# Attention with an exact low part: three of eight bf16 parts on ScalarE, a ring of four, evacuations apart, first value product three steps behind

### Which function is being tuned?

```python
xn = layernorm(x)                                  # x: (4, 4096, 1024)
qkv = xn @ qkv_w.T + qkv_b                         # 16 heads of 64
attn = softmax(q @ k.T * 64**-0.5) @ v             # all 4096 keys per query
out = x + attn @ proj_w.T + proj_b \
        + mean over the two routed experts of (gelu(xn @ W1[e] + b1[e]) @ W2[e] + b2[e])
```

### What does the change do?

Steps with i % 8 in (2, 3, 6) take `phi` on ScalarE, the other five of eight by the cast on VectorE. The ring of `p32` has four buffers in place of three, and `pv_hi` runs three steps behind the scores in place of two. ScalarE evacuates the sums after step 4 of the next block, as before, and the half of the result after step 7; the join moves from step 5 to step 8, and the work after two heads by six steps. VectorE works step by step in place of in pairs. The sums' round trip through DRAM moves from GpSimd's queue to SyncE's.

```diff
@@ -26,10 +26,26 @@
 SPH = NQB * NKP
 NBLK = H * NQB
 G = 4
-LA = 2
+LA = 3
 LB = 4
 PRING = 8
+XRING = 4
 NPC = 64
+
+
+def phi_by_act(i):
+
+    return i % 8 in (2, 3, 6)
+
+
+def count(pick, i):
+
+    full, rest = divmod(i + 1, 8)
+    return full * sum(pick(j) for j in range(8)) + sum(pick(j) for j in range(rest))
+
+
+def cast_by_dve(i):
+    return not phi_by_act(i)
 
 
 def chunk_tiles(c):
@@ -194,7 +210,7 @@
         qab = [sb(f"qab{i}", 8 + 32 * i, [128, NQ], BF) for i in range(2)]
         qcd = [sb(f"qcd{i}", 12 + 32 * i, [128, NQ], BF) for i in range(2)]
         vh = [sb(f"vh{i}", 16 + 32 * i, [128, 32, 128], BF) for i in range(2)]
-        p32 = [sb(f"p32{i}", o, [128, 1024], F32) for i, o in enumerate((24, 28, 56))]
+        p32 = [sb(f"p32{i}", o, [128, 1024], F32) for i, o in enumerate((24, 28, 56, 196))]
         ysb = [sb(f"ysb{i}", 60 + 2 * i, [128, 512], F32) for i in range(2)]
         phi = [sb(f"phi{i}", 128 + 2 * i, [128, 1024], BF) for i in range(PRING)]
         plo = [sb(f"plo{i}", 144 + 2 * i, [128, 1024], BF) for i in range(PRING)]
@@ -425,10 +441,10 @@
 
             def pv_hi(i):
                 h, kp, n = head_of(i), kp_of(i), i // NKP
-                if i % 2 == 0:
-                    tensor.wait_ge(s_phE, i // 2 + 1)
+                if phi_by_act(i):
+                    tensor.wait_ge(s_phE, count(phi_by_act, i))
                 else:
-                    tensor.wait_ge(s_phC, i // 2 + 1)
+                    tensor.wait_ge(s_phC, count(cast_by_dve, i))
                 if i % SPH == 0:
                     tensor.wait_ge(s_vd[h % 2], 16 * (h // 2 + 1))
                 if kp == 0:
@@ -628,24 +644,27 @@
                 if i == 0:
                     scalar.wait_ge(s_nsh, 1)
                 scalar.wait_ge(s_S, i + 1)
-                if i % 2 == 0:
+                if phi_by_act(i):
                     if i >= PRING:
                         scalar.wait_ge(s_BC, (i - PRING) // G + 1)
                     scalar.activation(out=phi[i % PRING][:], in_=ps_s[i % 2][:], func=AF.Exp,
                                       scale=0.125, bias=shift).then_inc(s_phE, 1)
-                if i >= 3:
-                    scalar.wait_ge(s_plo, i - 2)
-                scalar.activation(out=p32[i % 3][:], in_=ps_s[i % 2][:], func=AF.Exp,
+                if i >= XRING:
+                    scalar.wait_ge(s_plo, i - XRING + 1)
+                scalar.activation(out=p32[i % XRING][:], in_=ps_s[i % 2][:], func=AF.Exp,
                                   scale=0.125, bias=shift).then_inc(s_p32, 1)
 
-            def evac(n):
+            def evac_sums(n):
+                scalar.wait_ge(s_BC, (n + 1) * NKP // G)
+                if n >= 2:
+                    scalar.wait_ge(s_zp[n % 2], 16 * (n // 2))
+                scalar.activation(out=csb[n % 2][:], in_=ps_c[:], func=AF.Identity).then_inc(s_cs, 1)
+
+            def evac_half(n):
                 h = n // NQB
                 mine, other = 64 * (h % 2), 64 - 64 * (h % 2)
-                scalar.wait_ge(s_BC, (n + 1) * NKP // G)
                 if n >= 2:
                     scalar.wait_ge(s_o, n - 1)
-                    scalar.wait_ge(s_zp[n % 2], 16 * (n // 2))
-                scalar.activation(out=csb[n % 2][:], in_=ps_c[:], func=AF.Identity).then_inc(s_cs, 1)
                 scalar.activation(out=ysb[n % 2][mine:mine + 64, :], in_=ps_a[n % 2][other:other + 64, :],
                                   func=AF.Identity).then_inc(s_ys, 1)
 
@@ -659,10 +678,13 @@
             for i in range(NS):
                 exps(i)
                 if i % NKP == 4 and i >= NKP:
-                    evac(i // NKP - 1)
-                if i % (2 * SPH) == 22 and i >= 2 * SPH:
+                    evac_sums(i // NKP - 1)
+                if i % NKP == 7 and i >= NKP:
+                    evac_half(i // NKP - 1)
+                if i % (2 * SPH) == 28 and i >= 2 * SPH:
                     a_hi(i // (2 * SPH) - 1)
-            evac(NBLK - 1)
+            evac_sums(NBLK - 1)
+            evac_half(NBLK - 1)
 
             def gelu(m):
                 u, d = divmod(m, DC)
@@ -915,21 +937,21 @@
                         ln_lo(c + 1, 1)
 
             def split_lo(i):
-                vector.wait_ge(s_p32, i + 1)
-                if i % 2 == 0:
-                    vector.wait_ge(s_phE, i // 2 + 1)
+                if phi_by_act(i):
+                    vector.wait_ge(s_p32, i + 1)
+                    vector.wait_ge(s_phE, count(phi_by_act, i))
                     if i >= PRING:
                         vector.wait_ge(s_BC, (i - PRING) // G + 1)
                 else:
-                    vector.wait_ge(s_phC, i // 2 + 1)
-                vector.tensor_tensor(out=plo[i % PRING][:], in0=p32[i % 3][:], in1=phi[i % PRING][:],
+                    vector.wait_ge(s_phC, count(cast_by_dve, i))
+                vector.tensor_tensor(out=plo[i % PRING][:], in0=p32[i % XRING][:], in1=phi[i % PRING][:],
                                      op=ALU.subtract).then_inc(s_plo, 1)
 
             def cast_hi(i):
                 vector.wait_ge(s_p32, i + 1)
                 if i >= PRING:
                     vector.wait_ge(s_BC, (i - PRING) // G + 1)
-                vector.tensor_copy(phi[i % PRING][:], p32[i % 3][:]).then_inc(s_phC, 1)
+                vector.tensor_copy(phi[i % PRING][:], p32[i % XRING][:]).then_inc(s_phC, 1)
 
             def join(n):
                 h, qb = divmod(n, NQB)
@@ -963,18 +985,18 @@
                 vector.scalar_tensor_tensor(out=al[:], in0=ob[p % 2][:], scalar=bv_sb[:, p:p + 1], in1=ah[:],
                                             op0=ALU.add, op1=ALU.subtract).then_inc(s_al, 1)
 
-            for i in range(1, NS, 2):
-                cast_hi(i)
-                split_lo(i - 1)
+            for i in range(NS):
+                if cast_by_dve(i):
+                    cast_hi(i)
                 split_lo(i)
-                if i % NKP == 5 and i >= NKP:
+                if i % NKP == 8 and i >= NKP:
                     join(i // NKP - 1)
                 if i >= 2 * SPH:
                     if i % (2 * SPH) == 13:
                         z_inv(i // (2 * SPH) - 1)
-                    if i % (2 * SPH) == 19:
+                    if i % (2 * SPH) == 25:
                         a_norm(i // (2 * SPH) - 1)
-                    if i % (2 * SPH) == 25:
+                    if i % (2 * SPH) == 31:
                         a_lo(i // (2 * SPH) - 1)
             join(NBLK - 1)
 
@@ -1045,30 +1067,6 @@
                 for w in range(24, 56):
                     if max(SLOT[w - 2], ROUTE_AT + 3) == n:
                         gather(w)
-            for n in range(NBLK):
-                h, qb = divmod(n, NQB)
-                gpsimd.wait_ge(s_cs, n + 1)
...
@@ -1228,18 +1226,47 @@
             for k in range(2):
                 sync.dma_start(out=w1h[k][:], in_=WH_s[k]).then_inc(s_w1, 16)
                 sync.dma_start(out=w1l[k][:], in_=WL_s[k]).then_inc(s_w1, 16)
-            for h in range(1, H):
-                if h + 1 < H:
+            def st_zp(n):
+                h, qb = divmod(n, NQB)
+                sync.wait_ge(s_cs, n + 1)
+                sync.dma_start(out=ZP_s[h, :, qb * 512:(qb + 1) * 512],
+                               in_=csb[n % 2][0:128:32, :]).then_inc(s_zp[n % 2], 16)
+
+            def z_round(p):
+                for j in range(2):
+                    sync.wait_ge(s_zp[j], 64 * (p + 1))
+                if p >= 1:
+                    sync.wait_ge(s_zs, p)
+                sync.dma_start(out=zt[:], in_=ZP_s[2 * p:2 * p + 2].rearrange(
+                    "h a (p j) -> p h a j", j=16)).then_inc(s_zt, 16)
+                sync.wait_ge(s_rz, p + 1)
+                sync.dma_start(out=RZ_s[2 * p:2 * p + 2].rearrange("h (p j) -> p h j", j=16),
+                               in_=rz[:]).then_inc(s_rzs, 16)
+                sync.wait_ge(s_rzs, 16 * (p + 1))
+                if p >= 1:
+                    sync.wait_ge(s_on, p)
+                for j in range(2):
+                    sync.dma_start(out=rzb[64 * j:64 * j + 64, :],
+                                   in_=RZ_s[2 * p + j:2 * p + j + 1, :].broadcast_to([64, NQ])
+                                   ).then_inc(s_rzb, 16)
+
+            for n in range(NBLK):
+                h, qb = divmod(n, NQB)
+                if qb == 0 and 1 <= h < H - 1:
                     ld_qk(h + 1)
                     ld_v(h + 1)
-                else:
+                if qb == 0 and h == H - 1:
                     sync.wait_ge(s_BC, (h * SPH) // G)
                     ld_xc(0)
-                if h % 2 == 0:
-                    st_a(h // 2 - 1)
-
-            sync.wait_ge(s_BC, NS // G)
-            ld_xc(1)
+                if n >= 8 and n % 8 == 3:
+                    st_a(n // 8 - 1)
+                st_zp(n)
+                if n == NBLK - 1:
+                    sync.wait_ge(s_BC, NS // G)
+                    ld_xc(1)
+                if n % 8 == 7:
```

(2 more changed lines are left out.)

### Where does the old version spend its time?

How to read it: one execution, slowest core, us unless ns; L and a number is a source line. 1 busy time by engine, 2 the same in 40 slices (tenths; PEclk the granted TensorE clock), 3 DMA queues, 4 the chain that set the end, 5 groups by cost and what they waited for, 6 DMA issues and landing times.

```text
span 3893.6 us, 56522 instructions; the slowest of 8 cores (3876.8 to 3893.6 us)
## 1 busy us (share of the span) xinstructions
PE 3600.1 (92%) x20072; PEld 1487.2 (38%) x20072; DVE 2036.6 (52%) x2177; ACT 1973.8 (51%) x2056; POOL 219.3 (6%) x237
## 2 busy tenths in 40 slices
PE   7999999998888888888888898888888989999999
PEld 3344444443333333333333333333333434444444
DVE  5444334426777777777777787777777211100000
ACT  2222212217777777777787777777777312100000
POOL 1222122000000000000000000000000000000000
PEclk9999999999999999999999999999999989999999
DMA  8456556543101110111021011101200434422211
GB/s 225 137 156 191 179 162 165 165 119 120 34 8 49 34 34 23 34 47 43 1 56 34 12 45 34 34 23 34 51 28 1 129 132 157 152 78 100 98 33 33
DMA packets 124739, 310.65 MB, mean 80 GB/s; under 512 B 15768, under 2 KB 65048, under 8 KB 109360
## 3 DMA queue, kind: packets, MB, share of 16 engines
q1 hardware_dynamic: 115888, 280.65, 23.5%
q0 software_dynamic: 8576, 26.37, 2.9%
HBM read 201.43 MB, written 105.54 MB: 79 GB/s over the span
## 4 chain that ended last, share of the span: by engine, by line
PE 75%; ACT 10%; issue 10%; DMA 3%; DVE 1%; ACTq 0%; SPq 0%; DVEq 0%; POOL 0%; POOLq 0%
PE ps_s L421 9%; ACT p L638 8%; PE ps_s L422 7%; PE ps_a L455 6%; PE ps_c L463 6%; PE ps_a L440 5%; PE ps_s L394 2%; PE ps_s L395 2%; PE ps_s L396 2%; PE ps_s L390 2%; PE ps_s L391 2%; PE ps_s L392 2%; PE ps_s L509 1%; PE ps_s L510 1%; PE ps_s L511 1%
## 5 line engine op out<-in xcount | busy, mean ns | idle before, releaser
L925 DVE TENSOR_TENSOR plo<-p,phi 128x1024 bf16<-128x1024 f32 x1024 | 1205.0, 1219 | 0.0
L638 ACT ACTIVATE p<-ps_s,nsh 128x1024 f32<-128x1024 f32 x1024 | 1098.2, 1112 | 9.1 <-DVE plo L925 1.3
L421 PE MATMUL ps_s<-qab,kst 128*128 128x512 bf16 x2048 | 777.9, 380 | 228.7 <-ACT p L638 228.4
L634 ACT ACTIVATE phi<-ps_s,nsh 128x1024 bf16<-128x1024 f32 x512 | 570.1, 1113 | 436.4 <-PE ps_s L422 435.6
L422 PE MATMUL ps_s<-qcd,kst 128*128 128x512 bf16 x2048 | 776.0, 379 | 0.0
L932 DVE CAST phi<-p 128x1024 bf16<-128x1024 f32 x512 | 355.4, 694 | 542.8 <-ACT p L638 539.5
L440 PE MATMUL ps_a<-phi,vh 128*128 128x512 bf16 x2048 | 609.3, 379 | 2.4 <-DVE phi L932 2.3
L421 PEld LDWEIGHTS ps_s<-qab,kst 128*128 128x128 bf16 x2048 | 198.3, 97 | 663.3 <-issue 490.7
L440 PEld LDWEIGHTS ps_a<-phi,vh 128*128 128x128 bf16 x2048 | 194.8, 98 | 252.6 <-issue 32.4
L455 PE MATMUL ps_a<-plo,vh 128*64 128x512 bf16 x2048 | 269.8, 385 | 0.0
L463 PE MATMUL ps_c<-plo,ones 128*32 128x512 bf16 x2048 | 267.2, 382 | 0.0
(11 more groups left out here) (244 smaller groups left out, 4466.7 us busy)
## 6 DMA issues: line engine op xcount, KB each, us to landing
xn<-xN SPq DMA_DIRECT2D x32, 512.0 KB, 9.4
xt<-xT SPq DMA_DIRECT2D x16, 1024.0 KB, 16.4
V_s<-vt SPq DMA_DIRECT2D x16, 1024.0 KB, 5.3
vh<-V_s SPq DMA_DIRECT2D x16, 1024.0 KB, 11.5
wst<-wblk SPq DMA_DIRECT2D x24, 512.0 KB, 9.5
WH_s<-eoh SPq DMA_DIRECT2D x40, 256.0 KB
WL_s<-eol SPq DMA_DIRECT2D x40, 256.0 KB
KH_s<-ehi SPq DMA_DIRECT2D x64, 128.0 KB
```

The costliest lines, as they stand in the source:

```text
L421: tensor.matmul(dst, kk, qab[h % 2][:, qb * 512:(qb + 1) * 512], start=True, stop=False)
L634: scalar.activation(out=phi[i % PRING][:], in_=ps_s[i % 2][:], func=AF.Exp, scale=0.125, bias=shift).then_inc(s_phE, 1)
L638: scalar.activation(out=p32[i % 3][:], in_=ps_s[i % 2][:], func=AF.Exp, scale=0.125, bias=shift).then_inc(s_p32, 1)
L925: vector.tensor_tensor(out=plo[i % PRING][:], in0=p32[i % 3][:], in1=phi[i % PRING][:], op=ALU.subtract).then_inc(s_plo, 1)
```

### How fast was the old version?

| | before |
|---|---|
| time, median of 3 | 3895.84 us (3894.24 to 3896.28) |
| the profiled execution's own time, and the span of its slowest core | 3895.14 us, 3893.6 us |
| attention: first and last start of the score matmuls at L421 | 887.4 and 3024.0 us |
| PE busy | 3600.1 us (92%) |
| DVE busy, ACT busy | 2036.6 us (52%), 1973.8 us (51%) |
| granted clock of TensorE, mean of each core | 0.993 to 0.996 |
| granted clock in 2000 to 2200 us, slowest core | 1.00 |

### What happened to the run time?

Change in run time: -6.6%.

| | before | changed |
|---|---|---|
| time, median | 3895.04 us | 3637.82 us |
| its undisturbed runs | 3893.69 to 3896.28 us | 3635.89 to 3637.91 us |
| ratio to before, 95% interval | | 0.9338 (0.9321 to 0.9354) |
| span of the slowest core | 3893.6 us | 3634.4 us |
| score matmuls of attention, first and last start | 887.4 and 3024.0 us | 887.2 and 2763.2 us |

What follows compares the result with a forecast made beforehand. TensorE's order of work was taken to bound attention, with a stall in each group of four steps. From 3896 us, 218 for the stalls and 33 for evacuations and normalisations were subtracted, giving 3645 us, range 3615 to 3710.

Steps and rivals of the forecast that it cites:

- The stall behind each burst: In attention, TensorE's third score product waits for p in each four-step group; removing this saves 0.85 us in 256 groups, 218 us.
- The doubled steps end before the burst does: In attention, ScalarE's steps with two exponentials, moved to where TensorE's burst of 2.05 us covers them, finish within it.
- some stall was left: On TensorE in attention, the prediction saw no stall left once the period fell from 8.10 us to 7.25 us of work.
- The distance and the ring carry VectorE's lag: In attention, four p32 buffers and value products three steps behind the scores absorb VectorE's lateness; no time given.
- Evacuations and normalisations give back about half of 63 us, 33 us: In ScalarE's order in attention, time beyond the groups is 63 us; separation and slack save 33 us.
- VectorE just fits: In attention, eight subtractions and five casts take VectorE 13.2 us of the 14.5 us for eight steps.
- The clock as the way to a slower kernel: TensorE's granted clock in attention falls to a mean of 0.85, ending at 3978 us; slower by over 0.2% had chance 0.04.
- The partial loss by VectorE: In attention, VectorE at over 90% makes value products wait; called more likely than a clock drop, without size or own chance.
- Fewer exponentials: On ScalarE in attention, the prediction gave no term to the lower number of exponential passes.
- The work on SyncE's queue: The sums' DRAM round trip, moved to this queue, has tens of microseconds of slack.

### Why was the prediction right, and which of its reasons fell short?

Predicted were 3645 us; measured were 3637.8, 257 us less than before.

- **The stall behind each burst, 0.85 us in 256 groups, 218 us.** Right. The main cause of the measured outcome is this: in the kernel before, the step directly behind each burst was a doubled one, in which ScalarE takes the exponential twice; it wrote `phi` before the `p` that frees the score tile, and TensorE waited. The period of four steps fell from 8.10 to 7.25 us, and the score matmuls' wait for `p` from 228.4 to 12.8 us. With everything of the change kept but the doubled steps put behind the bursts again, the kernel took 3855.3 us, 217 more, at a period of 8.10 us. Two remarks on it missed. "The doubled steps end before the burst does" is not so where two of them follow each other: they end 0.67 us into the next group, which cost nothing, as only its second scores need them. And some stall was left: TensorE still waits 12.8 us for `p` and 5.4 for casts, 15 of these 18 us at the seven normalisations.
- **The distance and the ring carry VectorE's lag.** Half right, and the weight of it was missed: the prediction named it in half a sentence and gave it no term. With the distance put back to two steps the kernel took 3800.2 to 3802.5 us, 163 more: about one value product in each group met a cast that VectorE had not finished, and a block of 16 steps took 31.52 us for 29.03. The placement alone, in the kernel before, brought only 112 us of the 218, with 86.1 us of value products waiting for the cast; everything but the placement brought 37. The ring is not part of it: with three buffers the kernel took 3630.3 us. So placement and distance do not add: undoing either takes most of the gain away, as TensorE loses the time at one wait or the other. The two of them alone, without the rest, were not run.
- **Evacuations and normalisations give back about half of 63 us, 33 us.** Between the first and last score matmul the changed kernel has 1876.0 - 256 x 7.25 = 20 us beyond its groups, where the kernel before had 2136.6 - 256 x 8.10 = 63: 43 us came back in place of 33, and this term is the one that was mis-sized. That it came so near is in part luck, as it joined two changes of opposite sign. An ordinary block lost 0.94 us beyond its groups before (33.34 us) and 0.03 now (29.03), an estimate of 57 us over 63 blocks; with the two evacuations together again the kernel took 3678.8 to 3679.9 us, 41 more, by one wait of 0.63 us in each block, so their separation is most of it. The normalisations became dearer: one cost 0.8 us in two blocks before and costs 2.4 to 2.8 us in one block now, an estimate of 13 us more over seven of them. A score matmul waits there behind a ScalarE instruction of 2.00 us, and a value product behind a VectorE instruction of 2.35 us. The forecast was 7 us high: 10 by this term and 1 by the kernel before, put at 3896 where its median was 3895, less about 4, which are 1.6 us of longer end and 2 us between the difference of the spans (259.2) and that of the medians (257.2).
- **VectorE just fits.** Eight subtractions and five casts were put at 13.2 us of 14.5; busy it is for 91% of attention. The sum holds, but what decides is the order on the engine: at the same sum, but with the value product a step nearer, the kernel lost 163 us. A subtraction took 1223 ns. The Trainium skill, "VectorE: DVE Perf Modes", the section on the TRN2 errata, has a formula for a float32 `tensor_tensor` that gives an estimate of (1024 + 151) / 0.96 = 1224 ns; the trace agrees, though one input and the output are bf16 here.
- **The clock as the way to a slower kernel.** The granted clock stayed at 1.00 in attention with TensorE's gaps gone. The partial loss by VectorE, called more likely, came only in the normalisations: value products waited 5.4 us for casts in all.
- **Fewer exponentials.** The change also takes 128 passes off ScalarE, and the prediction gave this nothing. Rightly: with four steps of eight on ScalarE, all of them last before a burst and so as many passes as before, the kernel took 3626.6 to 3628.0 us.

The work on SyncE's queue was said to have slack. Neither it nor the later join was tried by itself, but the score matmuls lost no time to a load: 12.9 us of idle time in all, 12.8 of it for `p`.

### What carries over to other kernels?

When one engine's long burst alternates with short steps, put the feeder's extra work where the burst covers it and the work that frees a buffer first behind it; at equal totals that was 217 us of 3638 here. When work moves to another in-order engine, move its consumer back by a step as well, and do not expect either to pay in full without the other: here the placement alone gave 112 us, and everything but the placement gave 37. The Trainium skill, "Perfetto Trace Analysis", in its section on identifying performance opportunities, says of a gap that repeats that it can mean too few buffers; here the gap repeated in 256 groups, and changing the order of the exponentials removed it, while the fourth buffer of `p32` was worth nothing (3630 us with three). TensorE was waiting for one of two PSUM tiles of scores, and whether a third would have removed the gap as well was not tried.

### What did the runs show of the hardware?

An exponential of 128x1024 from PSUM has a duration of 1.11 us, but two in a row start 1.00 to 1.02 us apart (2007.10 and 2008.12, then 2009.11 and 2010.11 in the changed kernel's timeline), so a sum of durations overstates ScalarE by about a tenth. The Trainium skill, "VectorE: DVE Perf Modes", the section on the TRN2 errata, has 172 + 1024 cycles at 1.2 GHz for ScalarE from PSUM to SBUF, an estimate of 997 ns, which the distance of the starts bears out rather than the duration.

A cast and the subtraction that needs it start 0.80 us apart. VectorE in the changed kernel:

```profile
2005.80 0.70 DVE L954 CAST phi<-p 128x1024 bf16<-128x1024 f32 x1 [0.22 <-ACT p L654]
2006.60 1.23 DVE L947 TENSOR_TENSOR plo<-p,phi 128x1024 bf16<-128x1024 f32 x1
```

In the kernel before, where the subtraction behind a cast was that of another step, they were 0.62 us apart:

```profile
2032.47 0.69 DVE L932 CAST phi<-p 128x1024 bf16<-128x1024 f32 x1 [0.52 <-ACT p L638]
2033.09 2.35 DVE L925 TENSOR_TENSOR plo<-p,phi 128x1024 bf16<-128x1024 f32 x2
```

Stepping singly thus costs VectorE 0.18 us in each cast.
